# Attention kernel: where the next heads' loads, the bias table's load and half of an accumulation are placed

### What does this kernel compute?

```python
scores = jnp.einsum('bhqd,bhkd->bhqk', q, k) * SCALE
dist = jnp.abs(pos[None, :] - pos[:, None])
kb = -p * jnp.log1p(a * dist)
attn = jax.nn.softmax(scores + kb[None], axis=-1)
out = jnp.einsum('bhqk,bhkd->bhqd', attn, v)
out = out.transpose(0, 2, 1, 3).reshape(Bb, Ss, H * D)
return out @ out_w.T
...
x = x + s * g          # then the recurrent layer on layernorm(x)
```

### Which lines change?

The six loads of q and k for a head, sent together before, are sent one after each transposing DMA over six units. The table of a head is sent in four pieces in four of these units. VectorE adds the first half of each share to `s` itself, in four fused multiply-adds of 128 columns; GpSimd adds only the second half. The buffers of q and k now lie in the space of x, and x is loaded at the end of the attention's queue; VectorE's join of the first batch moves to the end of the attention, and GpSimd's joins of batches 1 and 2 wait until VectorE has normalised the batch before.

```diff
-def load_scores_in(sp, K, ix, s):
+def load_scores_in(sp, K, ix, s, parts):
...
+    for dst, to, kind, cols in scores_parts(K)[parts]:
+        sp.dma_start(dst[s][to, cols], q[rows, kind, cols]).then_inc(K.qk_in[s], DMA)
+
+
+def load_table(sp, K, g, s, k):
+
+    n = TAB // 4
+    tab = bass.AP(tensor=K.fscr.tensor, offset=(g * 2 + s) * FLEN + k * n, ap=[[1, P], [1, n]])
+    sp.dma_start(K.TB[s][:, k * n:k * n + n], tab).then_inc(K.tab_in[s], DMA)
...
+            def ahead(g, b, n, last):
+
+                it, s = g * B + b, (0 if 6 <= n < 12 else 1)
+                i = (n - 6) % BT
+                if i >= 6 or (n < 6 and isinstance(it, int) and it == 0) or (n >= 6 and last and b == B - 1):
+                    return
+                ix, due = (it, 0) if n < 6 else (it + 1, BT * (s + 1))
+                if i == 0:
+                    sp.wait_ge(s_ready, at(it, U, due))
+                load_scores_in(sp, K, ix, s, slice(i, i + 1 if i < 5 else 6))
+                if i >= 2 and b == (0 if n < 6 else B - 1):
+                    if i == 2:
+                        sp.wait_ge(biased, at(it, U, due))
+                    load_table(sp, K, g if n < 6 else g + 1, s, i - 2)
...
-                    if n in (BT, U - 1) and not (last and b == B - 1):
-                        s = n // (U - 1)
-                        sp.wait_ge(s_ready, at(it, U, BT * (s + 1)))
-                        sp.wait_ge(biased, at(it, U, BT * (s + 1)))
-                        load_scores_in(sp, K, it + 1, s)
-                        if b == B - 1:
-                            load_table(sp, K, g + 1, s)
+                    ahead(g, b, n, last)
...
+            sp.wait_ge(s_ready, NI * U)
+            for b in range(B):
+                sp.dma_start(K.X[:, b * BT:b * BT + BT, :],
+                             io["x"][b].rearrange("(t p) d -> p t d", p=P)).then_inc(K.x_in[min(b, 1)], DMA)
...
-                for c in range(2):
-                    v.wait_ge(op_ready, at(it, 4, 2 * hh + c + 1))
-                    v.wait_ge(added, at(it, 4, 2 * hh + c + 1))
-                    v.tensor_tensor(SH[c][:], ov[c][:], last_axis(inv[:, BT * h + 4 * c:BT * h + 4 * c + 4], D),
-                                    ALU.mult).then_inc(scaled, 1)
+                v.wait_ge(scaled, at(it, 4, 2 * hh + 2))
+                v.wait_ge(op_ready, at(it, 4, 2 * hh + 1))
+                for k in range(4):
+                    row = (it % B) * BT + k
+                    acc = K.SACC[:, row, :] if isinstance(row, int) else K.SACC[:, bass.ds(row, 1), :].rearrange("p o d -> p (o d)")
+                    ins = v.scalar_tensor_tensor(out=acc, in0=ov[0][:, k, :], scalar=inv[:, BT * h + k:BT * h + k + 1],
+                                                 in1=acc, op0=ALU.mult, op1=ALU.add)
+                ins.then_inc(scaled, 1)
+                v.wait_ge(op_ready, at(it, 4, 2 * hh + 2))
+                v.wait_ge(added, at(it, 2, hh + 1))
+                v.tensor_tensor(SH[:], ov[1][:], last_axis(inv[:, BT * h + 4:BT * h + 8], D),
+                                ALU.mult).then_inc(scaled, 1)
...
+            first, temp = slice(0, BT), SB[0][:].rearrange("p (t d) -> p t d", d=D)
+            v.wait_ge(K.x_in[0], DMA)
+            v.tensor_tensor(temp, K.SACC[:, first, :], K.G0[:, first, :], ALU.mult).then_inc(K.joined, 1)
+            v.wait_ge(K.joined, 1)
+            v.tensor_tensor(K.X[:, first, :], K.X[:, first, :], temp, ALU.add).then_inc(K.joined, 1)
...
-                for c in range(2):
-                    if there(u) and u % BT == BT - 2 + c:
-                        add_share(it, u // BT, c)
+                if there(u) and u % BT == BT - 1:
+                    add_share(it, u // BT)
...
             rstd(0)
+            g.wait_ge(xn_ready, 1)
             join(1)
             rstd(1)
+            g.wait_ge(xn_ready, 2)
             join(2)
```

More of the change, by code:

```diff
@@ L770, in _ @@
             for s in range(2):
-                load_scores_in(sp, K, 0, s)
-                load_table(sp, K, 0, s)
+                load_scores_in(sp, K, 0, s, slice(0, 6))
+                for k in range(4):
+                    load_table(sp, K, 0, s, k)
         @block.gpsimd
@@ L844, in _, with scores_parts @@
                         mm.then_inc(qk_ready, 1)
-def load_scores_in(sp, K, ix, s):
+def scores_parts(K):
+    low, high, every = slice(0, DH), slice(DH, P), slice(0, S)
+    return [(K.QS, low, 0, every), (K.QS, high, 1, every), (K.KS, low, 2, every), (K.KS, high, 2, every),
+            (K.KL, low, 3, every), (K.KL, high, 3, every)]
+def load_scores_in(sp, K, ix, s, parts):
     q = K.qkscr[bass.ds(ix % B * G + ix // B, 1)].rearrange("o p k c -> (o p) k c")
     rows = slice(s * DH, s * DH + DH)
[L851 to L862, removed]
+    for dst, to, kind, cols in scores_parts(K)[parts]:
[4 more added lines that the diff above has]
+    sp.dma_start(K.TB[s][:, k * n:k * n + n], tab).then_inc(K.tab_in[s], DMA)
 def attend(nc, K, io, sb, ps, sem):
@@ L896, in attend @@
     OL = [sb(f"out_t_lo{i}", [P, CH], BF16) for i in range(2)]
-    SH = [sb(f"share{i}", [P, 4, D]) for i in range(2)]
+    SH = sb("share", [P, 4, D])
     ot_hi, wo_ready = [sem(f"ot_hi{c}") for c in range(2)], sem("wo_ready")
@@ L1067, in bias_max @@
                 if t == 0:
-                    v.wait_ge(tab_in[s], (it + n // U) // B * DMA + DMA)
+                    v.wait_ge(tab_in[s], (it + n // U) // B * (4 * DMA) + 4 * DMA)
                 if not (isinstance(it, int) and it == 0 and n < 2):
@@ L1179, in low, with add_share @@
                 g.tensor_tensor(LQ[n % NL][:], PR[n % NP][:], PRB[n % NP], ALU.subtract).then_inc(low_made, 1)
-            def add_share(it, h, c):
-                g.wait_ge(scaled, at(it, 4, 2 * h + c + 3))
+            def add_share(it, h):
+                g.wait_ge(scaled, at(it, 4, 2 * h + 4))
                 g.sem_inc(add_begun, 1)
-                row = (it % B) * BT + 4 * c
+                row = (it % B) * BT + 4
                 acc = K.SACC[:, row:row + 4, :] if isinstance(row, int) else K.SACC[:, bass.ds(row, 4), :]
-                g.tensor_tensor(acc, acc, SH[c][:], ALU.add).then_inc(added, 1)
+                g.tensor_tensor(acc, acc, SH[:], ALU.add).then_inc(added, 1)
             def step(it, u, there):
@@ L1191, in step @@
                     low(it, u + LT)
-                for c in range(2):
-                    if there(u) and u % BT == BT - 2 + c:
-                        add_share(it, u // BT, c)
+                if there(u) and u % BT == BT - 1:
+                    add_share(it, u // BT)
             g.wait_ge(zeroed, 1)
-            g.nop().then_inc(added, 2)
+            g.nop().then_inc(added, 1)
             run(g, step)
 def recur(nc, K, io, sb, ps, sem):
-    x_in = [sem("x_again_in"), sem("x_rest_in")]
+    x_in = K.x_in
     vo_in = sem("vo_in")
@@ L1210, in recur @@
                                                         sem("s1_ready"), sem("s1_out"))
-    own, pool_own, joined = sem("recur_dve"), sem("recur_pool"), sem("joined")
+    own, pool_own, joined = sem("recur_dve"), sem("recur_pool"), K.joined
     aux_made, aux_out, lam_raw = sem("aux_made"), sem("aux_out"), sem("lam_raw")
@@ L1215, in recur @@
     neg_half = sb("neg_half1", [P, NT])
-    prod = [sb(f"s0_g0_{i}", [P, BT, D]) for i in range(2)]
+    prod = sb("s0_g0", [P, BT, D])
     lbf = sb("lora_b_f32", [3 * ER, F])
@@ L1257, in _ @@
         def _(sp):
[L1258 to L1262, removed]
             for dst, src in ((wq[:], io["q_w"]), (wk[:], io["k_w"]), (c1w[:], io["cs_w1"]),
@@ L1266, in _ @@
             sp.dma_start(base[:], io["decay"]).then_inc(w_in, DMA)
-            for b in range(1, B):
-                load_x(b)
             sp.dma_start(wv[:], io["v_w"]).then_inc(vo_in, DMA)
@@ L1286, in stats @@
             def stats(b):
-                if b >= 1:
-                    v.wait_ge(joined, b)
+                v.wait_ge(joined, b + 2)
                 row_stats(v, ch, X1, st, b, 1e-5, var_ready)
@@ L1339, in scan @@
                 v.tensor_tensor_scan(SC[:, n % 2, :], lam, pj[n % 2][:], 0.0, ALU.mult, ALU.add).then_inc(scanned, 1)
[L1341 to L1344, removed]
             for b in range(2):
@@ L1377, in join @@
                 if b >= 2:
-                    g.wait_ge(joined, b - 1)
-                g.tensor_tensor(prod[1][:], K.SACC[:, n, :], K.G0[:, n, :], ALU.mult).then_inc(pool_own, 1)
+                    g.wait_ge(joined, b + 1)
+                g.tensor_tensor(prod[:], K.SACC[:, n, :], K.G0[:, n, :], ALU.mult).then_inc(pool_own, 1)
                 g.wait_ge(pool_own, b)
-                g.tensor_tensor(X1[:, n, :], X[:, n, :], prod[1][:], ALU.add).then_inc(joined, 1)
+                g.tensor_tensor(X1[:, n, :], X[:, n, :], prod[:], ALU.add).then_inc(joined, 1)
             rstd(0)
+            g.wait_ge(xn_ready, 1)
             join(1)
             rstd(1)
+            g.wait_ge(xn_ready, 2)
             join(2)
@@ L1655, in run @@
```

(8 more changed lines are left out.)

### Where does the old version spend its time?

How to read it: one execution, slowest core, us unless ns; L and a number is a source line. 1 busy time by engine, 2 the same in 40 slices (tenths; PEclk the granted TensorE clock), 3 DMA queues, 4 the chain that set the end, 5 groups by cost and what they waited for, 6 DMA issues and landing times. The chain is left out here.

```text
span 1972.2 us, 39903 instructions
## 1 busy us (share of the span) xinstructions
PE 1810.4 (92%) x12356; PEld 1045.6 (53%) x12356; DVE 1516.9 (77%) x2940; ACT 1149.9 (58%) x1691; POOL 1471.9 (75%) x871
## 2 busy tenths in 40 slices
PE   3899989999599999999999899999999999599978
PEld 2655733333255555555555555555555555256656
DVE  8343579999688888788788788788788788688841
ACT  3454422222577777777777777777677777222133
POOL 4260047778699899899899899899899899555421
PEclk9799989999799999999999999999999999799989
DMA  4244325556598888888888888888888988500001
GB/s 141 97 157 166 102 84 164 163 174 205 134 179 181 195 185 180 190 185 180 194 184 177 187 184 178 196 184 179 196 181 173 196 183 169 122 0 1 1 6 38
DMA packets 714151, 295.29 MB, mean 150 GB/s; under 512 B 619264, under 2 KB 678658, under 8 KB 714064
## 3 DMA queue, kind: packets, MB, share of 16 engines
q1 hardware_dynamic: 674784, 245.23, 56.4%
q10 hardware_dynamic: 37248, 46.14, 6.7%
q0 software_dynamic: 2048, 3.15, 0.6%
HBM read 102.39 MB, written 58.85 MB: 82 GB/s over the span
## 5 line engine op out<-in xcount | busy, mean ns | idle before, releaser
L1179 POOL TENSOR_TENSOR probs_lo<-probs 128x1024 bf16<-128x1024 f32 x512 | 957.9, 1899 | 78.5 <-DMA probs_t_lo<-probs_lo 55.0
L1147 ACT ACTIVATE probs<-scores,neg_max 128x1024 f32<-128x1024 f32 x512 | 588.7, 1150 | 262.9 <-DVE neg_max L1073 224.2
L1073 DVE CUSTOM_DVE_ANT_0 scores<-score_ps,bias_tab 128x1024 f32<-128x1024 f32 x512 | 624.7, 1221 | 116.4 <-issue 114.0
L996 PE MATMUL score_ps<-k_hi_hi,q_hi_lo 128*128 128x512 bf16 x1024 | 393.0, 384 | 26.3 <-DVE ident_bf L1133 18.1
L997 PE MATMUL score_ps<-k_lo_lo,q_hi_lo 128*128 128x512 bf16 x1024 | 390.9, 382 | 0.0
L1005 PEld LDWEIGHTS turn_ps<-ident_bf,probs 128*128 128x128 bf16 x4096 | 271.8, 98 | 146.6 <-issue 25.4
L1005 PE MATMUL turn_ps<-ident_bf,probs 128*128 128x128 bf16 x4096 | 314.5, 220 | 20.7 <-ACT probs L1147 20.7
L1024 PE MATMUL pv_ps<-probs_t_hi,v_hi_lo 128*128 128x512 bf16 x1024 | 262.9, 380 | 10.5 <-DVE share L1113 7.1
L1154 ACT COPY probs_t_hi<-turn_ps 128x1024 bf16<-128x1024 bf16 x256 | 255.8, 999 | 21.3 <-PE turn_ps L1005 17.2
L843 PE MATMUL proj_ps<-xn_t,wqk 128*128 128x512 f32 x512 | 234.0, 611 | 13.1 <-DVEq L807 7.4
L750 POOL TENSOR_TENSOR qk_parts<-rotated,qk_parts 128x1024 bf16<-128x1024 f32 x64 | 136.0, 2126 | 123.3 <-ACT qk_parts L744 123.0
(11 more groups left out here) (221 smaller groups left out, 2383.7 us busy)
## 6 DMA issues: line engine op xcount, KB each, us to landing
qk_parts<-qk_parts ACTq DMA_DIRECT2D x64, 512.0 KB, 3.3
q_hi_lo<-qk_parts SPq DMA_DIRECT2D x128, 128.0 KB, 2.8
k_hi_hi<-qk_parts SPq DMA_DIRECT2D x128, 128.0 KB, 2.9
k_lo_lo<-qk_parts SPq DMA_DIRECT2D x128, 128.0 KB, 2.9
v_hi_lo<-v_parts SPq DMA_DIRECT2D x64, 256.0 KB, 3.2
bias_tab<-bias_by_distance SPq DMA_DIRECT2D x16, 960.0 KB, 6.2
probs_t_lo<-probs_lo SPq DMA_TRANSPOSE x512, 3.3
v_parts<-cos_tables ACTq DMA_DIRECT2D x12, 512.0 KB, 2.7
```

Of the source, the lines that this page charges most:

```text
L996: pe.matmul(o[:, cs[c]], QS[s][:, q], KS[s][:, cs[c]], start=True, stop=False)
L1073: v.tensor_tensor_reduce(SB[n % 2][:], sp_[n % 2][:], TB[s][:, j:j + S], -1.0, 3.0e38, ALU.add, ALU.min, neg_max[:, n % 16:n % 16 + 1]).th ...
L1147: act.activation(PR[n % NP][:], SB[n % 2][:], ACT.Exp, bias=neg_max[:, m:m + 1], scale=-1.0, accum_out=row_sum[:, m:m + 1]).then_inc(exped, 1)
L1179: g.tensor_tensor(LQ[n % NL][:], PR[n % NP][:], PRB[n % NP], ALU.subtract).then_inc(low_made, 1)
```

### How fast was the old version?

| | before |
|---|---|
| median of 3 runs | 1970.35 us (1968.36 to 1972.21) |
| profiled execution, its own time | 1973.92 us |
| its span in the profile | 1972.2 us |
| PE busy over the span | 1810.4 us (92%) |
| DVE busy | 1516.9 us (77%) |
| POOL busy | 1471.9 us (75%) |
| ACT busy | 1149.9 us (58%) |

### Did it help?

Run time went up by 3.1%.

The changed kernel takes 2030.79 us (median of 8 runs), the kernel before 1971.67 us in the same comparison: ratio 1.0309, 95% interval 1.0293 to 1.0325. It is 3.1% slower by that ratio (61 us; 59 us between the medians), where 1920 us was forecast.

The account below looks back on a forecast made before the run. The prediction took GpSimd as the attention stage's pace, with TensorE's busy share as a soft bound on the gain. It summed 1970 - 45 (stage) - 5 (x) = 1920 us, range 1893 to 1948.

Parts of the forecast that it names:

- GpSimd sets the pace, 17.27 us per share.: Attention stage: GpSimd's low parts and share adds follow without a gap, so GpSimd paces, repeating every 17.27 us per share.
- 81 us less work on GpSimd: Attention stage: one of two adds per share leaves GpSimd, 1.27 us, 64 times, so 81 us off the pacing engine.
- VectorE takes 26 us more, and TensorE becomes the pace with some new waits.: Attention stage: VectorE's fused adds cost 0.4 us more per share, 26 us in all, delaying TensorE's next accumulator; TensorE then paces.
- 45 us for the stage: Attention stage: the total saving forecast there, out of 136 us taken off GpSimd.
- its own bound from TensorE's busy share (43 us): Attention stage: TensorE is 192.70 of 200 us busy, so 3.65%, 43 us, is all that is left; called soft.
- The table in four pieces removes most of the 55.0 us.: Attention stage: loading the bias table in pieces should remove most of GpSimd's 55.0 us of waits for transposing DMAs.
- About 5 us of the wait for x go.: Recurrent layer: VectorE waited 6.09 us for x; loading x early saves about 5 us of that.
- The way named in which the time ends slower: Attention stage: small loads add 1 us per transposing DMA, holding GpSimd around tables; about 1985 us; chance of slower 0.08.

### Why was the prediction wrong?

The main cause is that the change sends the last load of each set too late. A share (one head of one batch, eight units of 128 query rows) needs six loads of q and k; the change sends the last of them five units before its use, and the last quarter of the bias table as late. In the changed kernel each of 62 shares (all but the first two) began its scores 0.12 us after that last load of q and k had landed; in the kernel before 4 of the 62 began within 0.2 us of it. With the spread of the loads of q and k undone alone (all six behind the first transposing DMA) the ratio to before fell from 1.0309 to 1.0130, 35 us; with the bias table also whole and early again it fell to 0.9959, another 34 us. VectorE's half of the adds costs 11 us of the rest (0.9959 with it, 0.9904 without it), and what is then left of the change, the early x with loads one or two units and the table up to one unit earlier, gains 19 us. The four sum to +61 us, the measured loss. In the profiled executions 8.7 of the last term's us lie behind the attention's last share, where the early x acts; the rest was not separated.

These sizes hold for undoing the parts in this order. With the loads still late, giving VectorE's half back to GpSimd made the kernel 50 us slower (1.0563), because GpSimd's adds lie in the way to the late load.

- "GpSimd sets the pace, 17.27 us per share." This step failed. The window that was read lies behind a table load, where GpSimd has a backlog. Once that is gone the kernel before takes 17.77 us per share and GpSimd waits for ScalarE; the settled pace is set elsewhere. VectorE lies on it: 0.45 us more on VectorE lengthened the plain share by as much. That TensorE is the other half of that loop is read from its waits and was not tested. So 81 us less work on GpSimd could not shorten the plain share, and in the kernel with whole table and early loads it gained only behind the tables, where shares of 16.43 us appear.
- "VectorE takes 26 us more, and TensorE becomes the pace with some new waits." Size and way were right: the four fused adds and the scaling hold VectorE 1.65 us per share (1042.06 to 1043.71 us in the changed kernel) where two scalings held it 1.20 us (1063.57 to 1064.77 us in the kernel before), and 64 x 0.45 is 29 us; TensorE's weight loads waited 46.9 us for the accumulators that VectorE frees, 19.6 us before. With the half on VectorE the plain share was 18.2 to 18.3 us in every kernel whose loads came in time, against 17.8 us without it. But the sum left this cost out: it took 45 us for the stage, 2 us over its own bound from TensorE's busy share (43 us), and subtracted the 26 us nowhere.
- "The table in four pieces removes most of the 55.0 us." GpSimd's wait for transposing DMAs did fall to 15.1 us. But the last piece is sent behind a transposing DMA five units before VectorE needs it, and in the kernel with early loads and both adds on GpSimd VectorE stood 4.30 and 5.32 us at the two heads of a pair, until that piece had landed some 4 us after its issue; so it was at all 14 tables. A wait of GpSimd, which buffers absorb and GpSimd makes up, became a wait of VectorE, which stops the scores. With the table whole and early and two adds on GpSimd, GpSimd waits 47.5 us and the kernel is still 36 us faster than with pieces (0.9904 against 1.0088). Four pieces sent early were not tried.
- The arrival of q and k had no term in the prediction, and it was one of 35 us. The last load followed the transposing DMA of unit 11, for the scores of unit 16. Between lie scores, bias, exponential, low part, transposing DMA and a load that takes 3.0 us to land: a loop. With a second add on GpSimd in that loop TensorE's wait for the loads grew from 51.1 to 124.7 us and the time to 2086.02 us; with the last load three units earlier (two per transposing DMA) the time was 2003.74 us, as with all six at once (2001.11 us).
- "About 5 us of the wait for x go." VectorE's wait of 6.09 us for x is gone, and the net was close: from the end of the last share's scaling to the first scan of the recurrent layer it took 33.3 us before (1696.0 to 1729.3) and 25.9 us after (1763.4 to 1789.3); 2.6 us of that were lost again behind it. That the net comes out near 5 us is partly luck: two normalisations became 4.2 us shorter each, and VectorE waited 4.94 us for GpSimd's join instead.
- The way named in which the time ends slower was 1 us more queue time per transposing DMA, and longer waits of GpSimd at the tables. It didn't happen: these DMAs landed in 3.3 us before and 3.2 us after, and GpSimd's waits for them fell. The time ended slower by lead, not by queue cost.

### What carries over to other kernels?

When a load is moved or cut, count the units from the issue of its last piece to its first use, and follow what that issue waits for; a load behind work that itself depends on the data closes a loop, and lead that falls short is then paid in every round (2030.79 us with five units of lead, 2003.74 us with eight). An engine without gaps in one window may be making up a delay: look at a window far from the last disturbance before calling it the pace. A stall in a stage that has a buffer before it and time to catch up can be cheaper than one in the stage that feeds it: 47.5 us of GpSimd's waits at the table went with a kernel 36 us faster than the one in which VectorE waited for it.

### What did the runs show of the hardware?

A load's time to land shrinks far less than its size: the whole table, 960 KB, took a median 6.2 us (kernel before), a quarter of it 3.7 us (changed kernel). A straight line through the two, an estimate, has 2.9 us that don't depend on size; the 128 KB loads of q and k, of another shape, took 3.0 us where that line has 3.3 us, so it is rough. The Trainium skill, "DMA: Bandwidth & Descriptors", section "Anatomy of one DMA — SWDGE (gpsimd) path", has a fixed part of about 2.0 us for DMAs issued from GpSimd; these came from the sync engine, and by that estimate the fixed part here is larger, with DMA engines that were busy 84 to 86% of the time.

The normalisation of the first batch became three times faster, though its code is unchanged: GpSimd's join now waits until it is done. VectorE and GpSimd, kernel before:

```profile
1709.02 6.32 DVE L87 TENSOR_SCALAR xn<-x,ln_mean_var,ln_rstd 128x128 f32<-128x128 f32 x8 [1.87 <-POOL ln_rstd L1372]
...
1709.96 2.37 POOL L1379 TENSOR_TENSOR s_g<-s,g 128x1024 f32<-128x1024 f32 x1 [0.97 <-DMA x<-in_x]
1712.41 2.34 POOL L1381 TENSOR_TENSOR x<-x,s_g 128x1024 f32<-128x1024 f32 x1
```

and VectorE and GpSimd after:

```profile
1771.42 2.14 DVE L87 TENSOR_SCALAR xn<-x,ln_mean_var,ln_rstd 128x128 f32<-128x128 f32 x8 [1.87 <-POOL ln_rstd L1391]
...
1773.70 2.35 POOL L1398 TENSOR_TENSOR s_g<-s,g 128x1024 f32<-128x1024 f32 x1 [2.31 <-DVEq L1316]
```

Beside GpSimd's join VectorE took 6.32 us, alone 2.14 us, while GpSimd's operation took 2.37 and 2.35 us: VectorE alone paid. Of its eight instructions two took 2.36 and 2.49 us, each about one operation of GpSimd, and the others 0.33 to 0.35 us. The Trainium skill, "SBUF — State Buffer", section "Who interferes with whom", says that VectorE's `tensor_scalar`, in its modes with two ports, and GpSimd contend for a shared pair of ports: whichever issues first has it for its whole instruction, and the other is blocked. The lengths agree; the order is less clear, since the second of the two slow instructions is recorded 0.07 us ahead of the GpSimd operation that it sat out (1712.34 and 1712.41 us). The gain was partly handed on: a later `tensor_scalar` of VectorE took 0.69 us before and 2.88 us in the changed kernel, beside the join that was moved.
